# Reordered set-up of a fused adaLN, scan and routed-FFN block: batch 0 of x loads first, gate bias rows are made earlier, the drive is read ahead of the sigmoid

## The diff under test

Three things are moved. The two halves of batch 0 of x are issued ahead of `wmod`, on a semaphore of their own, and the second half of batch 1 is issued by ScalarE's queue after its first activations and not before them. The eight bias instructions stand as one chain ahead of `take_rows(0)`, write to a buffer of their own, and the seven instructions on the modulation (`modt`, `ga_rep`) go from ahead of step 0 to behind it. `drive` is read out of PSUM when the projection is there, the sigmoid of the same bank waits for that, and TensorE's first seed of the scan waits for one sigmoid and not for both.

```diff
         @block.sync
         def _(sp):
+            sp.dma_start(x_all[0:HALF, 0, :, :], x_halves[0, 0]).then_inc(in_first, 16)
             sp.dma_start(wmod_sb[:, :], wmod).then_inc(in_wmod, 16)
-            for b in range(B):
+            sp.dma_start(bg3[:, :], b_gate.unsqueeze(0).broadcast_to([3, P])).then_inc(in_bg, 16)
+            for b in range(1, B):
                 sp.dma_start(x_all[0:HALF, b, :, :], x_halves[b, 0]).then_inc(in_x[b // 2], 16)
...
             act.dma_start(c_row[:, :], cond).then_inc(in_cond, 16)
-            for b in range(2):
-                act.dma_start(x_all[HALF:P, b, :, :], x_halves[b, 1]).then_inc(in_x[0], 16)
+            act.dma_start(x_all[HALF:P, 0, :, :], x_halves[0, 1]).then_inc(in_first, 16)
             act.wait_ge(pool_const, 1)
             a.activation(warm[:, 0:1], minus_half[:, 0:1], ACT.Silu)
             act.wait_ge(in_cond, 16)
             a.activation(c_silu[:, :], c_row[:, :], ACT.Silu).then_inc(c_silu_done, 1)
             a.activation(warm[:, 1:2], minus_half[:, 0:1], ACT.Sigmoid)
-            for b in range(2, B):
+            for b in range(1, B):
                 act.dma_start(x_all[HALF:P, b, :, :], x_halves[b, 1]).then_inc(in_x[b // 2], 16)
...
                 act.wait_ge(proj_done, g + 1)
+                act.wait_ge(drive_out, g + 1)
                 a.activation(delta[:, g * T:(g + 1) * T], bank[:, PROJ_B[g], :], ACT.Sigmoid,
...
+            dve.wait_ge(in_first, 32)
+            spread(lambda j: x_all[:, 0, j, :], stats1[:, 0], spread1)
             dve.wait_ge(ct_mm, 1)
             v.tensor_copy(c_silu_t[:, :], bank[:, SETUP_B, 0:B]).then_inc(ct_done, 1)
-            dve.wait_ge(in_x[0], 16 * N_X)
-            spread(lambda j: x_all[:, 0, j, :], stats1[:, 0], spread1)
             dve.wait_ge(spread1, 1)
             moments(0, 0, stats1, moments1)
+            dve.wait_ge(in_x[0], 32)
             spread(lambda j: x_all[:, 1, j, :], stats1[:, 1], spread1)
             dve.wait_ge(spread1, 2)
             moments(0, 1, stats1, moments1)
...
+            dve.wait_ge(in_bg, 16)
+            dve.wait_ge(pool_const, N_SETUP_CONST)
+            chain(v.tensor_copy(bg_part[:, 0, :], bg3[:, :]))
+            chain(v.tensor_tensor(bg_rest[:, 0, :], bg3[:, :], bg_part[:, 0, :], ALU.subtract))
+            chain(v.tensor_copy(bg_part[:, 1, :], bg_rest[:, 0, :]))
+            chain(v.tensor_tensor(bg_rest[:, 1, :], bg_rest[:, 0, :], bg_part[:, 1, :], ALU.subtract))
+            chain(v.tensor_copy(bg_part[:, 2, :], bg_rest[:, 1, :]))
+            chain(v.tensor_scalar_mul(bg_mix[:, :], bg_part[:, 0, :], ident[0:3, 0:1]))
+            chain(v.scalar_tensor_tensor(out=bg_mix[:, :], in0=bg_part[:, 1, :], scalar=ident[0:3, 1:2], in1=bg_mix[:, :],
+                                         op0=ALU.mult, op1=ALU.add))
+            v.scalar_tensor_tensor(out=bg_rows[:, :], in0=bg_part[:, 2, :], scalar=ident[0:3, 2:3], in1=bg_mix[:, :],
+                                   op0=ALU.mult, op1=ALU.add).then_inc(bg_done, 1)
             take_rows(0)
             take_rows(1)
...
+            dve.wait_ge(rows_dve, 2)
+            step(0, 0, False, True)
             dve.wait_ge(mod_mm, 1)
             raw = bank[:, SETUP_B, GA * B:NMOD * B].rearrange("p (m b) -> p m b", b=B)
             chain(v.tensor_copy(modt[:, GA:NMOD, :], raw))
...
-            def bias_rows(b):
...
-                bias_rows(b)
                 spread_h(b, par)
-            dve.wait_ge(rows_dve, 2)
-            step(0, 0, False, True)
             step(1, 1, True, True)
...
             for g in range(GROUPS):
-                dve.wait_ge(delta_out, g + 1)
+                dve.wait_ge(proj_done, g + 1)
                 v.tensor_scalar(drive[:, g * T:(g + 1) * T], bank[:, PROJ_B[g], :], small_rep[:, S + P:S + P + 1],
                                 None, ALU.add).then_inc(drive_out, 1)
...
             pe.wait_ge(drive_out, GROUPS)
-            pe.wait_ge(delta_out, GROUPS)
+            pe.wait_ge(delta_out, 1)
             a_all = a_block[:, :, :, :].rearrange("p b w s -> p (b w s)")
             seed(by_group(bank[:, SCAN[0], 0:COLS]), drive4[:, :, 0, :], True).then_inc(step_mm, 1)
             for n in range(1, SWEEP_STEPS):
                 k = n % SEG_LEN
                 dst = bank[:, SCAN[n % 2], 0:COLS]
+                if n == 1:
+                    pe.wait_ge(delta_out, GROUPS)
```

More of the change, by code:

```diff
@@ L110, in adaln_block @@
         bg_part = sb("bg_part", [3, 3, P], BF16)
-        bg_rest = wmod_sb[0:3, 512:768].rearrange("p (k d) -> p k d", k=2)
+        bg_rest = sb("bg_rest", [3, 2, P])
         bg_mix = sb("bg_mix", [3, P])
@@ L205, in adaln_block @@
         in_small = sem("in_small")
+        in_first = sem("in_first")
+        in_bg = sem("in_bg")
         in_x = [sem(f"in_x{k}") for k in range(B // 2)]
@@ L220, in adaln_block @@
         bg_done = sem("bg_done")
-        bg_chain = sem("bg_chain")
         small_done = sem("small_done")
@@ L377, in _ @@
             sp.dma_start(wg_sb[:, :], w_gate).then_inc(in_late, 16)
-            sp.dma_start(bg3[:, :], b_gate.unsqueeze(0).broadcast_to([3, P])).then_inc(in_late, 16)
             sp.dma_start(cls_sb[:, :], classifier).then_inc(in_late, 16)
@@ L860, in _ @@
             step(0, 0, False, True)
+            dve.wait_ge(mod_mm, 1)
+            raw = bank[:, SETUP_B, GA * B:NMOD * B].rearrange("p (m b) -> p m b", b=B)
+            chain(v.tensor_copy(modt[:, GA:NMOD, :], raw))
+            chain(v.tensor_scalar_add(modt[:, CB1, :], modt[:, CB1, :], 1.0))
+            both = modt[:, GA:GB + 1:GB - GA, :]
+            chain(v.tensor_scalar(mod_tmp[:, 0, :, :], both, 0.0, 2.0, ALU.is_ge, ALU.mult))
+            chain(v.tensor_scalar_add(mod_tmp[:, 0, :, :], mod_tmp[:, 0, :, :], -1.0))
+            chain(v.tensor_tensor(mod_tmp[:, 1, :, :], both, mod_tmp[:, 0, :, :], ALU.mult))
+            chain(v.scalar_tensor_tensor(out=both, in0=mod_tmp[:, 1, :, :], scalar=MOD_FLOOR,
+                                         in1=mod_tmp[:, 0, :, :], op0=ALU.max, op1=ALU.mult))
+            v.tensor_copy(ga_rep[:, :, :, :], modt[:, GA, :].rearrange("p (b4 g) -> p g b4", g=GROUPS).unsqueeze(3)
+                          .broadcast_to([P, GROUPS, BG, 2 * S])).then_inc(ga_done, 1)
             step(1, 1, True, True)
@@ L1203, in _ @@
             pe.wait_ge(in_small, 64)
-            pe.wait_ge(in_late, 64)
+            pe.wait_ge(in_late, 48)
             mm(bank[:, SETUP_B, AT_SMALL:AT_SMALL + S + P + 1], spread_rows[:, 0, :, :, :].rearrange("k b w s -> k (b w s)"),
```

## The computation

```python
mod = (silu(c) @ wmod).reshape(8, 6, 1, 128)           # sa, ca, ga, sb, cb, gb
h  = layernorm(x) * (1 + ca) + sa
xn = layernorm(h) * ln_gamma + ln_beta
delta = sigmoid(xn @ w_delta + b_delta)
drive = xn @ w_in + b_in
gate  = sigmoid(xn @ w_gate + b_gate)
hs: h_new = tanh((h * delta_t) @ A + drive_t)           # scan over 512 tokens
x  = x + ga * ((hs @ C) * gate + h)
h  = layernorm(x) * (1 + cb) + sb
x  = x + gb * routed_ffn(h)                             # top-6 of softmax, silu(gate) * up, down
```

## Baseline

| | |
|---|---|
| median of 3 runs | 402.62 us (400.87 to 406.24) |
| profiled execution | 402.35 us, its span 400.6 us |
| PE busy in the span | 377.0 us (94%) |
| DVE, ACT, POOL busy | 283.6, 247.1, 249.6 us |
| DVE, ACT busy in 12 to 20 us | 7.81, 6.26 of 8.00 us |
| DVE, ACT busy in 20 to 30 us | 9.76, 9.87 of 10.00 us |
| PE's share of the chain that ended last | 77% |

### One profiled run, no edit

One profiled execution on the slowest core, in us unless ns is written; L12 is line 12 of the kernel. 1 busy time (PEld: TensorE's weight loads), 2 busy tenths in 40 slices (PEclk: granted clock), 3 DMA queues, 4 the chain that ended last, 5 costly groups with the idle time before them and its releaser, 6 DMA issues.

```text
span 400.6 us, 6271 instructions
## 1 busy us (share of the span) xinstructions
PE 377.0 (94%) x1810; PEld 291.2 (73%) x1810; DVE 283.6 (71%) x767; ACT 247.1 (62%) x466; POOL 249.6 (62%) x285
## 2 busy tenths in 40 slices
PE   8476899999989989999999999999999999999994
PEld 5442487766867867887787878787887787788882
DVE  3999466266598569766967695788569766957663
ACT  3899664447736765756575757557764757555451
POOL 4688756542567567855776576658557856656662
PEclk9959999999999999999999999999999999999998
DMA  8991000000770992694179329904981694199201
GB/s 201 164 192 24 1 2 0 2 0 26 212 164 19 193 215 56 156 212 86 35 175 211 62 67 218 195 8 106 199 170 28 143 210 101 33 206 211 57 2 27
DMA packets 33931, 43.96 MB, mean 110 GB/s; under 512 B 2845, under 2 KB 16352, under 8 KB 33896
## 3 DMA queue, kind: packets, MB, share of 16 engines
q1 hardware_dynamic: 31704, 42.50, 51.0%
q10 hardware_dynamic: 2192, 1.05, 1.3%
HBM read 40.90 MB, written 2.64 MB: 109 GB/s over the span
## 4 chain that ended last, share of the span: by engine, by line
PE 77%; DVE 8%; ACT 4%; issue 3%; POOL 2%; DMA 1%; POOLq 0%; SPq 0%; DVEq 0%; ACTq 0%
PE bank L1350 21%; PE bank L1352 20%; PE bank L1351 20%; PE bank L1267 2%; PE bank L1346 2%; PE bank L1284 2%; PE bank L1241 1%; PE bank L1261 1%; PE bank L1246 1%; ACT xn_all L603 1%; DVE gu_raw L1076 1%; PE bank L1334 1%; PE bank L1370 1%; DVE stats L763 1%; DVE bank L1062 1%
## 5 line engine op out<-in xcount | busy, mean ns | idle before, releaser
L547 POOL TENSOR_TENSOR act_lo<-gu_raw,act_hi 128x512 fp32r<-128x512 f32 x127 | 165.1, 1305 | 107.7 <-ACT act_hi L703 102.5
L1062 DVE TENSOR_TENSOR bank<-gu_raw,bank 128x512 f32<-128x512 f32 x128 | 88.4, 691 | 69.1 <-ACT gu_raw L710 38.1
L703 ACT ACTIVATE act_hi<-gu_raw 128x512 fp32r<-128x512 f32 x128 | 80.3, 627 | 54.9 <-DVE gu_raw L1076 52.9
L710 ACT ACTIVATE gu_raw<-bank 128x512 f32<-128x512 f32 x128 | 75.7, 591 | 54.3 <-PE bank L1352 54.1
L1350 PE MATMUL bank<-h_hi,w_hi 128*128 128x512 f32 x256 | 104.7, 409 | 1.1 <-DVE gu_raw L1076 1.0
L1352 PE MATMUL bank<-h_hi,w_lo 128*128 128x512 f32 x256 | 101.4, 396 | 0.0
L1351 PE MATMUL bank<-h_lo,w_hi 128*128 128x512 f32 x256 | 101.3, 396 | 0.0
L1350 PEld LDWEIGHTS bank<-h_hi,w_hi 128*128 128x128 f32 x256 | 48.2, 188 | 15.2 <-DVE gu_raw L1076 2.1
L1352 PEld LDWEIGHTS bank<-h_hi,w_lo 128*128 128x128 f32 x256 | 48.2, 188 | 11.5
L1351 PEld LDWEIGHTS bank<-h_lo,w_hi 128*128 128x128 f32 x256 | 48.2, 188 | 9.9
L1350 PE MATMUL bank<-act_hi,w_hi 128*128 128x512 f32 x128 | 51.2, 400 | 2.1 <-DVE gu_raw L1049 1.5
(11 more groups left out here) (165 smaller groups left out, 508.9 us busy)
## 6 DMA issues: line engine op xcount, KB each, us to landing
scan_in<-kept_w SPq DMA_DIRECT2D x16, 512.0 KB, 14.1
route_own<-kept_w SPq DMA_DIRECT2D x16, 512.0 KB, 13.6
x_all<-kept_w SPq DMA_DIRECT2D x14, 512.0 KB, 5.9
rows_room<-kept_w SPq DMA_DIRECT2D x14, 512.0 KB, 10.7
gu_raw<-_L_ffn_gate_up_proj_dram SPq DMA_DIRECT2D x4, 512.0 KB, 9.9
rows_room<-kept_w SPq DMA_DIRECT2D x8, 256.0 KB, 8.1
out_dram<-dn_raw SPq DMA_DIRECT2D x16, 128.0 KB, 2.5
x_all<-in_L_attn_x_dram SPq DMA_DIRECT2D x8, 128.0 KB, 4.7
```

The lines of the kernel that those rows point to most:

```text
L547: g.tensor_tensor(act_lo[:, p % 4, :], act4[:, p % 4, :], act_hi[:, p % 4, :].bitcast(F32), ALU.subtract).then_inc(lo_done, 1)
L703: a.activation(act_hi[:, slot, :], act4[:, slot, :], ACT.Identity).then_inc(hi_done, 1)
L710: a.activation(silu_g[:, p % 2, :], bank[:, GATE_B[p % 2], :], ACT.Silu).then_inc(silu_done, 1)
L1062: v.tensor_tensor(bank[:, UP_B[p % 4], :], silu_g[:, p % 2, :], bank[:, UP_B[p % 4], :], ALU.mult).then_inc(gated_done, 1)
```

## On the chip

The kernel now needs 0.52% more time.

The changed kernel took 404.62 us (median of 22 runs, 402.62 to 408.19) against 402.83 us of the kernel before (22 runs): a ratio of 1.0052 with a 95% interval of 1.0034 to 1.0070, about 2.1 us slower. On another chip it gave 1.0065 (1.0038 to 1.0093).

What follows compares the result with a forecast made beforehand. In the first 48 us VectorE was taken to set the end to about 28 us, ScalarE from there; experts, TensorE-bound, untouched. Norm stage +0.5 and scan entry -0.5 us sum to about zero: 402.4 us, range 400.2 to 404.6.

Steps and rivals of the forecast that it cites:

- the norm stage: Stage ahead of the scan: ScalarE has little slack for a later start, so it ends 0.3 to 0.8 us later: +0.5.
- the bias chain: Eight chained bias instructions ahead of step 0, spaced like the modulation chain's at 0.21 us each: about 1.7 us.
- The gain from loading batch 0 first: At the start, batch 0's statistics and moments move into VectorE's 1.79 us wait for x: gain 0.5 to 1.2 us.
- Step 0 where it was, step 1 later by 1.0 to 1.3 us: Batch 0's scaling on VectorE starts about where it did; step 1 starts some 1.0 to 1.3 us later.
- 0.8 us given back by 28 us: Pieces taken out of the steps of batches 2 and 3 on VectorE give back 0.8 us by 28 us.
- The scan entry: Ahead of the first seed only the drive remains; the last sigmoid runs beside seed and first tanh: -0.5 us.
- The strongest way to the other side: Batch 1 lands at 7 us, ScalarE's earlier start absorbs the rest, norms end 1 us sooner: 401.0 us; over 2% faster 0.02.

## Looking back

### Why the prediction was wrong: the norm stage was sized at +0.5 us and cost 1.9 us

The forecast was 402.4 us, no change; measured were 404.62 against 402.83 us, 0.52% slower (0.34 to 0.70%). The main cause of the outcome is the chain of eight bias instructions put ahead of batch 0's scaling (step 0). It takes 2.4 us of VectorE at a place where VectorE runs without a gap and ScalarE waits for what comes behind it. Put alone into the kernel before, it made it 0.45% slower (0.20 to 0.70%), about 1.8 us; taken alone out of the changed kernel, which gave 1.0052 and, on another chip, 1.0065, it brought it to 1.0010 of before (0.9978 to 1.0043). The modulation chain (seven instructions on the shift, scale and gate vectors), now behind step 0, is the likely second part, not shown by the times: alone 1.0019 (0.9997 to 1.0041), and 1.0018 (0.9999 to 1.0036) when the bias chain and the late copy of `c_silu_t`, the activated condition that TensorE's first row matmuls need, are taken back and it stays. With all three back the loss is gone (0.9998, 0.9975 to 1.0021).

- **The gain from loading batch 0 first, forecast at 0.5 to 1.2 us: not there.** The forecast took VectorE's wait of 1.79 us ahead of the first statistics for a wait for batch 0. But the kernel before waits there for batches 0 and 1 together. Batch 0 had landed by 5.1 us, and the wait until 6.97 us was for the second half of batch 1. With batch 0 issued first its second half landed later, at 7.1 us in the changed kernel's first trace and at 5.7 to 7.1 us in seven traces with this order, against 5.1 to 5.5 us for all of batch 0 in four traces with `wmod` first. The first statistics started at 5.75 to 7.12 us (mean 6.36) against 6.97 to 7.48 us (mean 7.29), because they no longer wait for batch 1. What comes sooner can then run into the wait for batch 1 (0.66 us where the first statistics started at 5.83 us) and into the longer chain: the projections of that trace ended at 48.89 us, the later of the two traces of this kernel. The Trainium skill, "DMA: Bandwidth & Descriptors", section "Issuing engines are not separate DMA queues", says that transfers started by different engines run on the same 16 transfer engines and interleave. The traces fit that: with batch 0 first, `wmod` took 4.3 to 5.3 us from issue to landing where it had taken 3.0 to 3.4 us (it landed at 5.9 to 6.9 us and not at 3.8 to 4.2 us). That this sharing is what delayed the half of batch 0 was not tested.
- **The bias chain, forecast at 1.7 us: 2.4 us.** The size was taken from the modulation chain, 0.21 us for each instruction. The bias instructions stood 0.30 us apart (9.50 to 11.90 us). A subtraction of two inputs took 0.28 to 0.31 us on 3 partitions x 128 columns and a product of two inputs 0.18 us on 128 partitions x 16 columns: here the longer rows went with the longer time, and having only 3 partitions saved nothing.
- **Step 0 where it was, step 1 later by 1.0 to 1.3 us: missed.** Step 0 came 1.14 us and step 1 2.49 us later. The gain that should have paid for the bias chain was missing (in the first trace the first statistics started 0.15 us later), and the chain was longer. Before, the modulation chain filled a gap that was there anyway: step 0 has to wait for ScalarE's first norm of batch 0. With only this chain moved VectorE idled 1.33 us there, and did the chain's 1.5 us later on top.
- **0.8 us given back by 28 us: this step failed most plainly.** It took VectorE to set the end up to 28 us, as before. In the changed kernel VectorE came late enough to hold ScalarE up at its start: ScalarE's second norm of batch 0 began 1.75 us later (2.7 us in the second trace), and ScalarE then carried the chain without a gap from 24.16 us. The pieces taken out of the later steps were by then beside the path: from that second norm to the end of the projections it took 27.35 us in the kernel before with the modulation chain alone moved, which still had the pieces in the later steps, and 27.36 us with the bias chain alone moved, which had not.
- **A term the forecast left out: the gate rows.** TensorE makes them from the modulation chain's result, and ScalarE takes them ahead of its second norm of batch 0. They were ready later, and in the second trace TensorE had idled 4.15 us before them; the granted clock was 0.50 (1.2 GHz) from 18 to 20 us, the 16 matmuls took 3.68 us and not 2.05, and ScalarE waited 0.87 and 1.03 us for them. With the bias instructions back in the later steps TensorE had idled 2.69 us, and the same matmuls took 2.05 us.
- **The copy of `c_silu_t` behind the first statistics, left out too:** it costs nothing that the times show while the bias chain is there (1.0071 with the copy back, 1.0065 without, on one chip), as VectorE reaches the rows only behind the bias chain, at 11.35 us with the copy back and at 11.82 and 11.27 us without.
- **The scan entry, forecast at -0.5 us: right in mechanism, and mostly lost in the changed kernel.** From the end of the projections to the first state matmul 2.82 us before, 2.29 us with this part alone, 2.65 us in the changed kernel. There VectorE's first product met GpSimd's addition of the residual (49.65 to 50.91 us) and took 0.77 us for 0.29. The Trainium skill, "SBUF — State Buffer", section "SBUF: two separate sides", says that a VectorE instruction with two inputs from SBUF and a GpSimd instruction that reads SBUF need the same pair of ports, and that the one that starts first holds it for its whole length while the other is blocked. The trace agrees in the main: the product ended at 51.07 us, 0.16 us behind the addition (less than its own 0.29 us, so not all of it waited), and where the addition was over in time, as with the bias pieces back in the later steps (49.80 us against a product at 49.97 us), the product took 0.29 us and the entry 2.28 us.

The strongest way to the other side had been named as faster (401.0 us, norms 1 us sooner). It was the wrong side: the forecast named no way in which the loads bring nothing and the work put ahead costs its full length.

What remains open: how often TensorE runs at half speed in the set-up, since each kernel has one or two traces; and with it how the loss splits between the bias chain and the modulation chain. By the times the first is at least 0.20% alone; the second is not clear of zero. Open too is what a wait of its own for batch 0 would bring with the old order of loads, where batch 0 was there at 5.1 us and VectorE began at 6.97 us; no such kernel was run.

### What to carry to other kernels

Before you move small instructions ahead, ask what the engine would have done at the new place and at the old one. Two microseconds of three-partition work cost nearly in full where an engine is on the path (here 7 to 22 us: 2.4 us of it, moved alone, brought the end of the projections 2.2 us later), and bring nothing back from where another engine has become the limit. A chain that fills a wait which is there anyway is free only in that place. Before you reorder loads, read in the kernel which transfers a wait is for: here it was for two batches, and the one that was moved ahead had landed 1.8 us before that wait ended. In the traces the costs of such moves don't add: three parts (bias chain, load order with the late copy, modulation chain) each brought the projections about 2.2 us later, and all together 1.9 to 2.3 us. In the times they need not be out of line with a sum (0.45, 0.14 and 0.19% alone, 0.52 and 0.65% together, each to within 0.2 to 0.3%). So take parts away as well as putting them in alone, and let the times judge, as one trace holds one draw of landing times and clock.

### What the runs showed of the hardware

- The landing of batch 0 of x (256 KB) moved by 1.4 us between executions and kernels with one order of loads (5.7 to 7.1 us). The 128 KB of it that ScalarE's queue issued at 1.42 us took 4.3 to 5.7 us to land with 384 KB of `wmod` issued at 1.55 us (seven traces); issued at 1.43 or 1.44 us, with `wmod` issued at 0.79 us, it took 3.6 to 4.0 us (four traces).
- The same 16 matmuls of 128 columns for the first rows took 2.0 us in three traces and 3.5 to 3.8 us in eight, though the granted clock shown for some of the latter was 1.00. For the gate rows the slow case (3.55 to 3.78 us, four traces) goes with a granted clock of 0.50 to 0.52 in a stretch of 2 us that they filled, after 3.10, 4.15, 4.96 and 6.14 us without a matmul. In the changed kernel's first trace they followed an idle time of 1.17 us, at a granted clock of 1.00, and took 2.05 us; after 2.64 and 2.69 us, in two others, they took 2.05 us as well.
- A VectorE product of two SBUF inputs that met a running GpSimd addition took 0.63 to 0.77 us and not 0.29 us, in four traces, and ended 0.15 to 0.16 us behind the addition.
- Instructions on 3 x 128 elements stood 0.21 to 0.38 us apart in a chain on VectorE, those on 128 partitions x 8 to 32 columns 0.20 to 0.22 us.
